# Keeping x1 in local memory, a narrower set of wide tiles, and an earlier copy of group 2's scores

## The edit

x1 gets a tile of its own, into which the second norm writes and from which the transposes, the residual of layer 1 and the result read or in which they write; the stores to the scratch and the load from it go, with their waits. Out of `BESIDE` go the tiles that stand beside stage 2 or 3 of `scale1` alone and beside `products_high`, as far as nothing else names them: 12 tiles (17, 23, 38, 45, 54, 59, 69, 70, 85, 86, 101, 102) turn from wide to narrow. And `copy_ab` of group 2 moves in `post_last` from behind the last statistics of group 3 to ahead of its residual addition.

```diff
--- before.py
+++ after.py
@@ -152,7 +152,8 @@
 W_LOW_AT = {m + 3: r for m, r in PRODUCT_AT.items()}
 
 ELU_AT = {(4, 10): 0, (4, 14): 1, (5, 2): 2, (5, 10): 3, (5, 14): 4, (6, 13): 5, (7, 9): 6, (8, 9): 7}
-BESIDE = (set(SCALE_AT) | set(PRODUCT_AT) | {m + 1 for m in PRODUCT_AT} | set(W_HIGH_AT) | set(W_LOW_AT) | {19} |
+BESIDE = ({m for m, (_, stages) in SCALE_AT.items() if set(stages) - {2, 3}} | set(PRODUCT_AT) |
+          {m + 1 for m in PRODUCT_AT} | set(W_LOW_AT) | {19} |
           {M_AT[at] for at in ELU_AT})
 
 
@@ -185,6 +186,7 @@
         adj_in = sb("adj_in", [P, 2, 2, GROUP], I32)
         xt_wh = sb("xt_wh", [P, NT * H * DV], F32)
         xk = sb("xk", [P, 2, GT, F], F32)
+        x1 = sb("x1", [P, NT, F], F32)
         w_t = sb("w_t", [P, 4, FT, F], F32)
         w1 = sb("w1", [P, FT, F], F32)
         prod_e = sb("prod_e", [P, EARLY, PT, DX], F32)
@@ -256,7 +258,6 @@
         x_t = xt_wh[:, 0:NG * FT * GROUP].rearrange("p (g f n) -> p g f n", g=NG, f=FT)
         turned = w_t[:, 1:3, :, :].rearrange("p w t f -> p (w t f)").rearrange("p (f n) -> p f n", f=FT)
         wh = xt_wh[:, :].rearrange("p (t h d) -> p t h d", t=NT, h=H)
-        x1_all = xt_wh[:, 0:NT * F].rearrange("p (t f) -> p t f", f=F)
 
         w_hi = place["w_hi"].bitcast(BF16).rearrange("p (h t d) -> p h t d", h=H, t=NT)
         w_lo = place["w_lo"].bitcast(F16).rearrange("p (h t d) -> p h t d", h=H, t=NT)
@@ -274,7 +275,6 @@
 
         ps = ctx.enter_context(nc.psum_tensor("ps", [P, 8, 512], F32))
         a_dram = nc.dram_tensor("a_scratch", (NG, H, GROUP), F32, kind="Internal").ap()
-        x1_dram = nc.dram_tensor("x1_scratch", (N, F), F32, kind="Internal").ap()
 
         s_wq = sem("wq_loaded")
         s_wk = sem("wk_loaded")
@@ -320,7 +320,6 @@
         s_z = sem("residual_added")
         s_ln2 = sem("second_norm_factors")
         s_x1 = sem("x1_made")
-        s_x1s = sem("x1_stored")
         s_ab = sem("ab_copied")
         s_ar = sem("a_rows_made")
         s_as = sem("a_rows_stored")
@@ -341,7 +340,6 @@
         s_n = sem("n_made")
         s_o1 = sem("ctx1_filled")
         s_c1 = sem("ctx1_scaled")
-        s_x1l = sem("x1_loaded")
         s_ee = sem("elu_exp_made")
         s_elu = sem("elu_made")
         s_ln3 = sem("last_norm_factors")
@@ -411,8 +409,7 @@
 
             def load_x(g):
                 if g >= 2:
-                    sp.wait_ge(s_x1s, DMA * (g - 1))
-                    sp.wait_ge(s_fill, JOB["T2", g - 2, 1] + 1)
+                    sp.wait_ge(s_z, 2 * (g - 1))
                 src = x[g * GROUP:(g + 1) * GROUP, :].rearrange("(t p) f -> p t f", p=P)
                 sp.dma_start(xk[:, g % 2, :, :], src).then_inc(s_xk[g % 2], DMA)
 
@@ -437,12 +434,6 @@
             def store_a(g):
                 sp.wait_ge(s_ar, g + 1)
                 sp.dma_start(a_dram[g].rearrange("h (t n) -> (h t) n", t=GT), a_rows[:, :]).then_inc(s_as, DMA)
-
-            def store_x1(g):
-                sp.wait_ge(s_x1, g + 1)
-                dst = x1_dram[g * GROUP:(g + 1) * GROUP, :].rearrange("(t p) f -> p t f", p=P)
-                sp.dma_start(dst, xk[:, g % 2, :, :]).then_inc(s_x1s, DMA)
-
 
             sp.dma_start(w_t[:, 0, :, :], WqT.rearrange("(t p) f -> p t f", p=P)).then_inc(s_wq, DMA)
             load_xt(0)
@@ -480,8 +471,6 @@
                         stack_q(1, p)
                 if 1 <= g < NG - 1 and c >= 6:
                     stack_q(g + 1, c - 6)
-                if g >= 2 and c == 0:
-                    store_x1(g - 2)
                 if g >= 2 and c == 1:
                     load_x(g)
                 if g >= 2 and c == 5:
@@ -500,26 +489,19 @@
             sp.wait_ge(s_as, DMA * 2)
             for i in range(EARLY):
                 load_a(i)
-            store_x1(NG - 2)
             store_a(NG - 2)
-            store_x1(NG - 1)
             store_a(NG - 1)
             sp.wait_ge(s_as, DMA * NG)
             for i in range(EARLY, LOADS):
                 load_a(i)
-                if i == 4:
-                    sp.wait_ge(s_x1s, DMA * NG)
-                    sp.wait_ge(s_pr0, 2)
-                    sp.wait_ge(s_pr, 2 * len(W_PIECES) - 2)
-                    sp.dma_start(x1_all, x1_dram.rearrange("(t p) f -> p t f", p=P)).then_inc(s_x1l, DMA)
             o = out.rearrange("(t p) f -> p t f", p=P)
             for i in range(NG - 1):
                 sp.wait_ge(s_res, i + 1)
-                sp.dma_start(o[:, GT * i:GT * i + GT, :], x1_all[:, GT * i:GT * i + GT, :]).then_inc(s_out, DMA)
+                sp.dma_start(o[:, GT * i:GT * i + GT, :], x1[:, GT * i:GT * i + GT, :]).then_inc(s_out, DMA)
             for i, done in ((0, (s_resv, 1)), (2, (s_res, NG))):
                 sp.wait_ge(*done)
                 two = slice(GT * (NG - 1) + i, GT * (NG - 1) + i + 2)
-                sp.dma_start(o[:, two, :], x1_all[:, two, :]).then_inc(s_out, DMA)
+                sp.dma_start(o[:, two, :], x1[:, two, :]).then_inc(s_out, DMA)
             sp.wait_ge(s_out, DMA * (NG + 1))
 
         @block.gpsimd
@@ -688,7 +670,7 @@
                     pe.wait_ge(s_add, adds_until(PER_G * (g + 1) - 1))
                 elif f == 0:
                     pe.wait_ge(s_x1, g + 1)
-                src = (ctx0 if kind == "T1" else xk)[:, g % 2, :, :]
+                src = ctx0[:, g % 2, :, :] if kind == "T1" else x1[:, GT * g:GT * g + GT, :]
                 for t in range(GT):
                     last = nc.tensor.transpose(o[:, t * P:t * P + P], src[:, t, f * P:f * P + P], ident[:, :])
                 last.then_inc(s_fill, 1)
@@ -934,7 +916,7 @@
 
                 act.wait_ge(s_ln2 if second else s_lnf, g + 1)
                 z = ctx0[:, g % 2, t, :]
-                return nc.scalar.activation(xk[:, g % 2, t, :] if second else z, z, ACT.Identity,
+                return nc.scalar.activation(x1[:, GT * g + t, :] if second else z, z, ACT.Identity,
                                             scale=rstd[:, t:t + 1], bias=shift[:, t:t + 1])
 
             def post(g, u):
@@ -1030,7 +1012,7 @@
             def result(t):
 
                 act.wait_ge(s_ln3, max(t // GT, 1))
-                done = nc.scalar.activation(x1_all[:, t, :], ctx1[:, t, :], ACT.Identity,
+                done = nc.scalar.activation(x1[:, t, :], ctx1[:, t, :], ACT.Identity,
                                             scale=rstd[:, t % HT:t % HT + 1], bias=shift[:, t % HT:t % HT + 1])
                 if t % GT == GT - 1:
                     done.then_inc(s_res, 1)
@@ -1237,6 +1219,7 @@
                     did(nc.vector.scalar_tensor_tensor(out=z[:, t, :], in0=z[:, t, :], scalar=mv[:, t, 0:1],
                                                        in1=gamma_all[:, :], op0=ALU.subtract, op1=ALU.mult))
                 mask1(2)
+                copy_ab(("AB", NG - 2, 0))
                 settled()
                 dve.wait_ge(s_lnf, NG)
                 for i in range(2):
@@ -1247,13 +1230,12 @@
                 settled()
                 statistics(z, range(GT))
                 spread(GT)
-                copy_ab(("AB", NG - 2, 0))
                 products_low(1)
                 mask1(3)
                 mask1(4)
                 dve.wait_ge(s_ln2, NG)
                 for t in range(GT):
-                    last = nc.vector.tensor_scalar(xk[:, g % 2, t, :], z[:, t, :], mv[:, t, 0:1],
+                    last = nc.vector.tensor_scalar(x1[:, GT * g + t, :], z[:, t, :], mv[:, t, 0:1],
                                                    rstd[:, t:t + 1], ALU.subtract, ALU.mult)
                 last.then_inc(s_x1, 1)
 
@@ -1310,8 +1292,7 @@
                 if r == 2 and i == 0:
                     dve.wait_ge(s_wh1, NG)
                     dve.wait_ge(s_whc, 2 * NG)
-                    dve.wait_ge(s_x1s, DMA * NG)
-                    dve.wait_ge(s_fill, JOB["T2", NG - 1, 1] + 1)
+                    dve.wait_ge(s_x1, NG)
                 if r >= 4:
                     dve.wait_ge(s_wlo, r - 1)
                 nc.vector.tensor_tensor(prod(r)[:, :, i * DV:(i + 1) * DV], wh[:, tiles, h, :],
@@ -1400,9 +1381,9 @@
                 tiles, cols = slice(t0, t0 + n), slice(h * D, h * D + D)
                 e, o = elu_e[:, p % 4, 0:n, :], ctx1[:, tiles, cols]
                 if p == 0:
-                    dve.wait_ge(s_x1l, DMA)
+                    dve.wait_ge(s_x1, NG)
                 dve.wait_ge(s_ee, p + 1)
-                did(nc.vector.scalar_tensor_tensor(out=e, in0=e, scalar=1.0, in1=x1_all[:, tiles, cols],
+                did(nc.vector.scalar_tensor_tensor(out=e, in0=e, scalar=1.0, in1=x1[:, tiles, cols],
                                                    op0=ALU.min, op1=ALU.add))
                 settled()
                 nc.vector.scalar_tensor_tensor(out=o, in0=o, scalar=0.0, in1=e,
@@ -1529,7 +1510,7 @@
             dve.wait_ge(s_ln3, 3)
 
             for t in range(3 * GT, 3 * GT + 2):
-                last = nc.vector.tensor_scalar(x1_all[:, t, :], ctx1[:, t, :], rstd[:, t % HT:t % HT + 1],
```

(1 more changed line is left out.)

## The program it belongs to

```python
def _layernorm(x, axis=-1, eps=1e-5): ...

# layer 0: q, k, v = x @ W.T + b, 4 heads of 64; columns in chunks of 256
scores = jnp.einsum('bhnd,bhjcd->bhnjc', q, kc) / jnp.sqrt(Dh)
scores = jnp.clip(scores, -10.0, 10.0)
scores = jnp.where(mask == 0, -10.0, scores)
attn = jax.nn.softmax(scores, axis=-1)          # within each chunk
ctx = jnp.einsum('bhnjc,bhjcd->bhnd', attn, vc)
out = ctx @ Wo.T + bo + x
out = layernorm(out) * gamma + beta
x1 = _layernorm(x + out)

# layer 1
Wh = (x1 @ W) per head
e = s_src[:, :, None, :] + s_dst[:, None, :, :]  # Wh . a_src, Wh . a_dst
e = jnp.where(e > 0, e, 0.2 * e)
alpha = softmax of e over the neighbours (axis=2)
out = elu(alpha @ Wh)
x = _layernorm(x1 + out)
```

## Baseline

| | |
|---|---|
| time, median of 3 runs | 578.17 us (574.63 to 578.76) |
| profiled execution, its own time | 577.03 us |
| span of the profiled core (core 2, the slowest of 561.4 to 575.2 us) | 575.2 us |
| TensorE matmul busy | 502.8 us (87%) |
| VectorE busy | 469.6 us (82%) |
| ScalarE busy | 441.1 us (77%) |
| GpSimd busy | 289.5 us (50%) |
| mean granted TensorE clock, by core | 0.973 to 0.985 |

### Profiler output for the unedited kernel

How to read it: one execution, slowest core, us unless ns; L and a number is a source line. 1 busy time by engine, 2 the same in 40 slices (tenths; PEclk the granted TensorE clock), 3 DMA queues, 4 the chain that set the end, 5 groups by cost and what they waited for, 6 DMA issues and landing times.

```text
span 575.2 us, 21513 instructions; the slowest of 8 cores (561.4 to 575.2 us)
## 1 busy us (share of the span) xinstructions
PE 502.8 (87%) x9180; PEld 413.9 (72%) x9180; DVE 469.6 (82%) x950; ACT 441.1 (77%) x892; POOL 289.5 (50%) x203
## 2 busy tenths in 40 slices
PE   8899899899778899979898977779979997799992
PEld 5577677567555577657666656779969997799992
DVE  2788799898989999899989897876958873767864
ACT  2488777797788986888987878836958895889694
POOL 0466556677998978898968898520000000000102
PEclk9999999899999999999999989989989997999997
DMA  7553643421223322124421110110130271301013
GB/s 211 137 148 98 135 129 95 111 75 39 75 76 82 104 77 74 41 74 112 112 76 38 40 45 32 38 39 3 34 44 3 40 175 13 40 17 26 3 40 110
DMA packets 32191, 41.13 MB, mean 71 GB/s; under 512 B 2592, under 2 KB 20704, under 8 KB 32096
## 3 DMA queue, kind: packets, MB, share of 16 engines
q1 hardware_dynamic: 30816, 39.23, 26.5%
q10 hardware_dynamic: 1280, 0.53, 0.3%
HBM read 29.23 MB, written 4.23 MB: 58 GB/s over the span
## 4 chain that ended last, share of the span: by engine, by line
PE 48%; DVE 20%; issue 13%; ACT 12%; DMA 4%; SPq 2%; POOL 1%; ACTq 0%; DVEq 0%; POOLq 0%
PE ps L833 15%; PE ps L840 10%; PE ps L781 9%; PE ps L762 7%; DVE room L1276 6%; ACT room L930 5%; ACT ps L964 4%; PE ps L705 3%; DVE room L1301 2%; DMA room<-room 2%; PE ps L663 2%; DVE stats L1170 2%; DMA b_qkv<-bv 1%; DVE edge L1105 1%; PE ps L667 1%
## 5 line engine op out<-in xcount | busy, mean ns | idle before, releaser
L543 POOL TENSOR_TENSOR room<-room 128x1024 f16<-128x1024 f32 x112 | 218.6, 1962 | 84.2 <-ACT room L930 84.2
L930 ACT ACTIVATE room<-room,consts 128x1024 f32<-128x1024 f32 x128 | 148.2, 1157 | 62.0 <-DVE room L1276 60.8
L781 PEld LDWEIGHTS ps<-room 128*128 128x128 bf16 (+1 forms) x4096 | 138.5, 99 | 59.9 <-issue 41.1
L781 PE MATMUL ps<-room 128*128 128x65 bf16 (+1 forms) x4096 | 145.6, 194 | 29.3 <-DVE room L1301 24.9
L1276 DVE SCALAR_TENSOR_TENSOR room<-ps,clip_hi 128x1024 f32<-128x1024 f32 x128 | 154.8, 1210 | 12.7 <-PE ps L762 11.9
L1018 ACT ACTIVATE room<-adj_in,b_step 128x1024 fp8e4<-128x1024 f32 (+1 forms) x144 | 142.8, 1044 | 28.3 <-DVE room L1360 27.6
L762 PE MATMUL ps<-room 128*128 128x512 f16 x512 | 133.0, 383 | 5.6 <-DMA room<-room 5.3
L833 PE MATMUL ps<-room 128*128 128x130 bf16 (+3 forms) x2048 | 121.5, 212 | 2.3 <-DVE room L1360 2.0
L833 PEld LDWEIGHTS ps<-room 128*128 128x128 fp8e4 x2048 | 102.9, 99 | 3.9 <-DVE room L1360 2.4
L964 ACT ACTIVATE ps<-ps,rden 128x64 f32<-128x64 f32 x448 | 100.7, 295 | 4.7 <-DVE rden L1291 4.2
L1360 DVE TENSOR_TENSOR room<-room,edge 128x512 uint16<-128x512 uint16 (+1 forms) x144 | 55.8, 395 | 42.1 <-PE ps L840 31.4
(11 more groups left out here) (121 smaller groups left out, 477.8 us busy)
## 6 DMA issues: line engine op xcount, KB each, us to landing
adj_in<-adjT SPq DMA_DIRECT2D x32, 512.0 KB, 4.2
room<-room SPq DMA_DIRECT2D x32, 128.0 KB, 2.4
adj_in<-a_scratch SPq DMA_DIRECT2D x8, 512.0 KB, 7.3
xt_wh<-xT SPq DMA_DIRECT2D x4, 512.0 KB, 5.8
xk<-x SPq DMA_DIRECT2D x4, 512.0 KB, 4.2
x_scratch<-xk SPq DMA_DIRECT2D x4, 512.0 KB, 3.4
xt_wh<-x_scratch SPq DMA_DIRECT2D x1, 2048.0 KB, 9.2
room<-room SPq DMA_DIRECT2D x28, 64.0 KB, 2.1
```

The lines of the kernel that those rows point to most:

```text
L543: nc.gpsimd.tensor_tensor(probs_lo[:, k % LOWS, :, :], probs[:, k % PROBS, :, :], probs_hi[:, k % PROBS, :, :], ALU.subtract).then_inc(s_l ...
L781: last = nc.tensor.matmul(ps[:, 4 + k % 2, t * DV:t * DV + width], p[:, slot, j, t * P:t * P + P], v[:, c, h, j, :], start=(j == 0 and t = ...
L930: nc.scalar.activation(probs[:, k % PROBS, :, :], probs[:, k % PROBS, :, :], ACT.Exp, scale=0.125, bias=consts[:, 0:1]).then_inc(s_e0, 1)
```

## Forecast, written ahead of the run

The prediction took TensorE to set the pace in layer 1. It summed 2.5 us for the copy, 3 for the narrow tiles and 3.5 for the reload to 9 us, giving 569 us, range 563 to 575.5.

## Timing with the edit

The edit saved 2.9% of the run time.

The kernel takes 560.21 us (median of 4 runs) against 577.89 us before, 17.7 us less; the ratio is 0.9708, with a 95% interval of 0.9625 to 0.9792. In a later comparison on another chip the same kernel stood at 0.9777 (0.9698 to 0.9855). Forecast were 569 us and a range down to 563.

What follows compares the result with a forecast made beforehand.

Steps and rivals of the forecast that it cites:

- The earlier copy: Between the layers: group 2's score copy fits VectorE's earlier gap, removing TensorE's 3.03 us wait; taken as 2.5 us.
- The narrow tiles: Layer 1: twelve tiles save at most 0.42 us each; four beside casts count nothing, the other eight give about 3 us.
- The feared limit by VectorE: Layer 1: added masks make VectorE the limit and stops move to remaining loads; about 580 us, chance of slower 0.05.
- The reload: Layer 1: x1's reload fills DMA engines, TensorE stands 5.06 us mid-tile; removal worth 3.5 us, load of scores may cost 2.
- Other cores stop at other places: Across the cores: stops fall at different places, so the slowest core keeps some of the reload's cost; no separate size.
- The later stops: Elsewhere than the reload: three shorter such stops, likened to the remaining load of scores, which may still cost 2 us.

## Review

### Why the prediction fell short

The kernel became 17.7 us faster where 9 us were forecast. The main cause is that all three parts shorten what TensorE does or waits for, and TensorE sets the pace of layer 1: with the reload of x1 gone its instructions arrive in time, twelve tiles take 0.42 us less each, and the copy, now earlier, no longer holds up its jobs between the layers. Two of the three were forecast too small. Over the eight cores, the stretch of the tiles fell by 15.5 us, from 185.8 to 170.3. Of these, 6.1 us come from the reload (62.0 to 55.9 us between tiles 64 and 112 with x1 kept in local memory alone), 5.0 from the twelve narrow tiles, 2.7 from the earlier copy; the remaining 1.7 us are mostly stops before tile 32 that happened to be shorter. The 6.1 us hold chance too: in three other executions with the reload these tiles took 3.4 us (the copy alone moved), 4.2 us (the tiles alone narrowed) and 4.9 us (both) longer than without it, so the reload and the narrow tiles are about equal. On the core that set the time before, tiles 64 to 112 took 11.7 us longer than without the reload.

- **The earlier copy, forecast at 2.5 us: right.** VectorE's gap took the copy, TensorE's wait of 3.03 us went, and the transposes of x1 started 2.6 us earlier on the mean, with everything behind them. With the copy alone moved, tile 16 came 2.7 us earlier, though the time stayed the same (ratio 1.0001), probably because stops covered it on the slowest core.
- **The narrow tiles, forecast at 3 us: right in kind, mis-sized.** The step that failed is that VectorE was nearly full beside the casts of tiles 17, 23, 38 and 45, so that these were worth nothing. In 40 us around them VectorE was busy for 36.4, and a second mask of 0.43 us for each still fitted: it rose to 38.7, and TensorE stayed busy for 39.9 of the 40. Where no stop interferes, all twelve saved their 0.42 us: 0.9 us between tiles 16 and 32 and 1.6 between 32 and 64 with the tiles alone changed, and 2.5 between 64 and 112 (53.4 us after the whole change, 55.9 with x1 in local memory alone). The feared limit by VectorE did not come.
- **The reload, forecast at 3.5 us: right in kind, mis-sized.** In place of 3.5 us it was worth 6.1 on the mean of the cores, and 11.7 on the slowest. It was said that TensorE stood for its instructions, which holds, and that the load of scores issued at the same place would go on costing 2 us. That is the step that failed; the load of scores costs nothing there alone: in the four profiled executions without the reload, and in the one with the load moved later, none of 40 cores stops in tile 64 (in none of them did two neighbours issue that load of scores closer than 2.9 us). In the five with 2 MB loaded there, all 40 stop, for 0.9 to 6.3 us.
- **"Other cores stop at other places" was wrong.** All stop in the same matmul, where a new block of instructions is due. How long depends on the neighbour: 0.9 to 2.0 us where the neighbouring core's load of 2 MB did not overlap, 1.0 to 6.3 us where it did.
- **The later stops were counted as independent of the reload, and were not.** Before, cores 0 and 1 began their reloads 2.8 us apart, and behind the stops they issued the next loads of scores 0.5 us apart; these landed after 8.5 and 8.2 us, and both cores stopped again, in tile 80, for 3.1 and 1.2 us. In the four executions without the 2 MB load no core stops for over 0.4 us from tile 80 on, and none does with the 2 MB loaded unused, where no neighbours began within 5.9 us of each other. That the reload brings neighbours into step is read from the issue times; no run changed the distance between cores. On the slowest core of before, tiles 64 to 112 took 67.6 us, 11.7 more than the 55.9 without the reload.

That it is the traffic of the reload, and not a wait for it, is shown by two kernels: with the same 2 MB loaded at the same place into memory that nothing reads, the stop came back on all eight cores; with that load moved behind the load of scores for pass 6, it left tile 64 and stood in tile 80. That TensorE stands for its instructions shows in all ten profiled executions: ahead of each of the 113 stops of over 0.5 us in the tiles that have no visible releaser, a packet of the instruction queue starts 2.2 to 3.4 us before TensorE goes on. Whether the block waits in the DMA engines or in the memory behind them, no run separates.

The Trainium skill, "Runtime: NRT & Kernel Launch", section "Instruction fetch mechanics", says that an engine draws its instructions in blocks of 16 KiB through a DMA queue of its own while it runs, and that the cost of a block's edge is mostly hidden. The trace agrees on the block (72 packets of the instruction queue carry 1.18 MB, 16.4 KB each) and, in tile 64 after the change, on "hidden"; with 2 MB in flight the edge took up to 6.3 us, and there the measurement decides.

The time itself is that of the slowest of eight cores, and so holds chance as well. The parts alone gave ratios of 0.9952 (x1), 0.9953 (tiles) and 1.0001 (copy), which add up to 0.9%, while the whole change gave 2.2 to 2.9%. A likely reason, not shown, is that a part shows fully only once the stops no longer choose the slowest core. The slowest core after the change is indeed of another kind: it reached the tiles at 379.0 us, 10.6 later than the slowest core before (368.4), and took the shortest time of all eight for them (167.9 us), so what it lost lies in layer 0. How much of the 17.7 us on the first chip is such chance can't be told closely; beside each other on another chip, tiles and copy gave about 7 us and the whole change about 12.8.

### What to carry to other kernels

A stop of TensorE in the middle of a tile, with no releaser and at the same matmul on every core, was here a late block of instructions: look at the instruction queue and at what bulk transfer ran beside it, and count the transfer's cost there even when nothing waits for it. Price a change of many tiles by the engine that sets their pace, and ask of the helper engine only whether its busy time plus the new work still fits into the window. Where the slowest of several cores is the metric, read parts from stretches of the trace on all cores, since the time of one part alone can be covered by chance.

### What the runs showed of the hardware

- Neighbouring cores (0 and 1, 2 and 3, 4 and 5, 6 and 7) slow each other's loads: a load of 2 MB at tile 64 landed after 8.6 to 10.7 us alone or ahead of its neighbour's, and after 11.2 to 13.6 us when the neighbour had begun 2.8 to 5.4 us earlier. A load of scores of 512 KB landed after about 5 us alone and after 7 to 9 us when the neighbour issued its own within a microsecond. The Trainium skill, "HBM Reference", section "Specifications (TRN2)", says that two cores share the bandwidth of one HBM domain; these landings agree that two cores share something, and that it is the bandwidth no run here separates.
- Stops of up to 4.1 us in tiles 24 and 28 go with such loads of scores, with or without the change: cores 4 and 5 after the change issued theirs 0.6 us apart, they landed after 7.2 and 6.9 us, and the cores stopped for 2.5 and 1.4 us.
- After a stop of 1.43 us the matmuls went on at the pace of before (0.64 us for 16 of 65 columns), after one of 4.98 us more slowly for about 4 us, at a granted clock of 0.50 (1.07 us for 16 of 65 columns, 1.92 us for 16 of 130 where 1.07 is usual). The window with the 5.06 us stop before had a granted clock of 0.66, between the two levels of 1.2 and 2.4 GHz.
